# Attention scores by one 32-bit product per tile, and another place for a join in the first pass

## The edit

Keys and queries are held once, as 32-bit values, and not as two parts. The scores of a group are one 32-bit product of 96 columns, and VectorE reads them in one operation. VectorE's subtraction for a projected key or query tile is gone; the next projection waits for ScalarE's copy. The second buffer of the values in the beginning was the low part of the queries; it has memory of its own now (v_low). In the first pass ScalarE copies the transposed probabilities of tile 0 before it joins the first expert rows, where it joined them before that copy.

```diff
-        kT_both = sb("kT", [P, 2, NB, KCOLS], f32r)
-        kT = kT_both[:, 0, :, :], kT_both[:, 1, :, :]
+        kT = sb("kT", [P, NB, KCOLS])
...
-        qT = pair("qT", [P, NB, NQ, HG, QB])
+        qT = sb("qT", [P, NB, NQ, HG, QB])
+        v_low = sb("v_low", [P, VS, DM], f32r)
...
-        p_main, p_small = p_scores[:, :, 0, 0:KW], p_scores[:, :, 1, 0:KW]
+        p_tiles = p_scores[:, :, 0, 0:KW]
...
# ScalarE
-                    nc.scalar.copy(kT[0][:, b, W:KCOLS], src[:, :]).then_inc(item_hi, 1)
+                    nc.scalar.copy(kT[:, b, W:KCOLS], src[:, :]).then_inc(item_out, 1)
...
-            def a_step(g, s, last):
+            def a_step(g, s, last, joining=False):
...
+                if joining:
+                    rows_joined(g, 0, last)
+                    rows_hi(g, 0)
                 if s == 1:
                     act.wait_ge(out_mm, unit(g, 0))
                     for name in ("o0", "o1"):
...
             a_step(0, 0, False)
-            rows_joined(0, 0, False)
-            rows_hi(0, 0)
+            a_step(0, 1, False, True)
             with act.Fori(0, G - 1) as g:
-                for s in range(1, STEPS):
+                for s in range(2, STEPS):
                     a_step(g, s, False)
-                a_step(g + 1, 0, False)
-            for s in range(1, STEPS):
+                for s in range(2):
+                    a_step(g + 1, s, False)
+            for s in range(2, STEPS):
                 a_step(G - 1, s, True)
...
# VectorE
-            def item(g, half, i):
-                kind, n = ITEM[i]
-                b = half % 2
-                src = p_item[(half * NI + i) % 2]
-                dve.wait_ge(item_hi, nth(g, half, i) + 1)
-                if kind == "k":
-                    nc.vector.tensor_tensor(kT[1][:, b, W:KCOLS], src[:, :], F(kT[0])[:, b, W:KCOLS],
-                                            ALU.subtract).then_inc(item_out, 1)
...
-                            nc.vector.scalar_tensor_tensor(scores, p_small, SCALE, mask[:, 2:3, :].to_broadcast([P, 4, KW]),
-                                                           ALU.mult, ALU.add).then_inc(s_masked, 1)
-                        dve.wait_ge(s_masked, unit(g, s + 1))
-                        nc.vector.scalar_tensor_tensor(scores, p_main, SCALE, scores, ALU.mult, ALU.add
-                                                       ).then_inc(s_read, 1)
+                            nc.vector.scalar_tensor_tensor(scores, p_tiles, SCALE, mask[:, 2:3, :].to_broadcast([P, 4, KW]),
+                                                           ALU.mult, ALU.add).then_inc(s_read, 1)
...
# TensorE
-                            q_hi, q_lo = cut(qT, A, b, 4 * t + c, A, A)
                             keys = slice(j * W + i * QB, j * W + i * QB + KW)
-                            nc.tensor.matmul(p_scores[:, c, :, 0:KW], q_hi, kT_both[:, :, b, keys],
-                                             start=True, stop=False, skip_group_check=True)
-                            ins = nc.tensor.matmul(p_scores[:, c, 1, 0:KW], q_lo, kT[0][:, b, keys],
-                                                   start=False, stop=True, skip_group_check=True)
+                            ins = nc.tensor.matmul(p_scores[:, c, 0, 0:KW], qT[:, b, 4 * t + c, :, :], kT[:, b, keys],
+                                                   start=True, stop=True, skip_group_check=True)
```

More of the change, by code:

```diff
@@ L131, in build @@
         stage = sb("stage", [P, 4, 1024])
-        kT_both = sb("kT", [P, 2, NB, KCOLS], f32r)
-        kT = kT_both[:, 0, :, :], kT_both[:, 1, :, :]
+        kT = sb("kT", [P, NB, KCOLS])
         v_both = sb("v", [P, NB, 2, TB, 2, HD], f32r)
         v = v_both[:, :, 0, :, :, :], v_both[:, :, 1, :, :, :]
-        qT = pair("qT", [P, NB, NQ, HG, QB])
+        qT = sb("qT", [P, NB, NQ, HG, QB])
+        v_low = sb("v_low", [P, VS, DM], f32r)
         w_v = w_e, w_o
-        v_new = [h[:, 1, :, :, :].rearrange("p j h q -> p (j h q)").rearrange("p (s n) -> p s n", s=VS) for h in qT]
+        v_new = [qT[:, 1, :, :, :].rearrange("p j h q -> p (j h q)").rearrange("p (s n) -> p s n", s=VS).bitcast(f32r), v_low]
         ring_all = sb("ring", [P, 2 * 4 * KS + 2 * DM])
@@ L235, in build @@
         v_in = [sem("v_in0"), sem("v_in1")]
-        item_mm, item_hi, item_out = sem("item_mm"), sem("item_hi"), sem("item_out")
-        s_mm, s_masked, s_read, s_max = sem("s_mm"), sem("s_masked"), sem("s_read"), sem("s_max")
+        item_mm, item_out = sem("item_mm"), sem("item_out")
+        s_mm, s_read, s_max = sem("s_mm"), sem("s_read"), sem("s_max")
         p_exp, p_inv, p_norm = sem("p_exp"), sem("p_inv"), sem("p_norm")
@@ L505, in _ @@
             for b in range(NB):
-                nc.gpsimd.memset(F(kT[0])[:, b, 0:W], 0.0)
-                nc.gpsimd.memset(F(kT[1])[:, b, 0:W], 0.0)
+                nc.gpsimd.memset(kT[:, b, 0:W], 0.0)
                 nc.gpsimd.memset(F(v_both)[0:W, b, :, 0, 0, :], 0.0)
@@ L624, in item @@
                 if kind == "k":
-                    nc.scalar.copy(kT[0][:, b, W:KCOLS], src[:, :]).then_inc(item_hi, 1)
+                    nc.scalar.copy(kT[:, b, W:KCOLS], src[:, :]).then_inc(item_out, 1)
                 else:
-                    nc.scalar.copy(qT[0][:, b, :, n, :],
-                                   src[:, :].rearrange("p (j q) -> p j q", j=NQ)).then_inc(item_hi, 1)
+                    nc.scalar.copy(qT[:, b, :, n, :],
+                                   src[:, :].rearrange("p (j q) -> p j q", j=NQ)).then_inc(item_out, 1)
             def v_hi_half(n):
@@ L795, in _ @@
         def _(dve):
-            for signal in (s_masked, s_read, s_max, p_inv, p_norm, pt_lo, o_lo, out_acc, x_lo, y_bias):
+            for signal in (s_read, s_max, p_inv, p_norm, pt_lo, o_lo, out_acc, x_lo, y_bias):
                 dve.sem_inc(signal, FREE)
@@ L803, in link @@
                 dve.wait_ge(dve_chain, chain[0])
-            def item(g, half, i):
-                kind, n = ITEM[i]
-                b = half % 2
-                src = p_item[(half * NI + i) % 2]
-                dve.wait_ge(item_hi, nth(g, half, i) + 1)
-                if kind == "k":
-                    nc.vector.tensor_tensor(kT[1][:, b, W:KCOLS], src[:, :], F(kT[0])[:, b, W:KCOLS],
-                                            ALU.subtract).then_inc(item_out, 1)
-                else:
-                    nc.vector.tensor_tensor(qT[1][:, b, :, n, :], src[:, :].rearrange("p (j q) -> p j q", j=NQ),
-                                            F(qT[0])[:, b, :, n, :], ALU.subtract).then_inc(item_out, 1)
             def v_lo_half(n):
@@ L982, in _ @@
                 v_lo_half(n)
-            item(0, 0, 0)
             dve.wait_ge(table_mm, 1)
@@ L988, in _ @@
             nc.vector.memset(pr_zero, 0.0)
-            for i in range(1, NI):
-                item(0, 0, i)
             def add_out(g, u, last):
@@ L1020, in a_pass @@
                 for s in range(STEPS):
[L1021 to L1024, removed]
                     if s < T:
@@ L1030, in a_pass @@
                         if s % TB == 0:
-                            nc.vector.scalar_tensor_tensor(scores[:, 0:2, :], p_small[:, 0:2, :], SCALE, mask[:, 0:2, :],
+                            nc.vector.scalar_tensor_tensor(scores[:, 0:2, :], p_tiles[:, 0:2, :], SCALE, mask[:, 0:2, :],
                                                            ALU.mult, ALU.add)
-                            nc.vector.scalar_tensor_tensor(scores[:, 2:4, :], p_small[:, 2:4, :], SCALE,
+                            nc.vector.scalar_tensor_tensor(scores[:, 2:4, :], p_tiles[:, 2:4, :], SCALE,
                                                            mask[:, 2:3, :].to_broadcast([P, 2, KW]),
-                                                           ALU.mult, ALU.add).then_inc(s_masked, 1)
+                                                           ALU.mult, ALU.add).then_inc(s_read, 1)
                         else:
-                            nc.vector.scalar_tensor_tensor(scores, p_small, SCALE, mask[:, 2:3, :].to_broadcast([P, 4, KW]),
-                                                           ALU.mult, ALU.add).then_inc(s_masked, 1)
-                        dve.wait_ge(s_masked, unit(g, s + 1))
-                        nc.vector.scalar_tensor_tensor(scores, p_main, SCALE, scores, ALU.mult, ALU.add
-                                                       ).then_inc(s_read, 1)
+                            nc.vector.scalar_tensor_tensor(scores, p_tiles, SCALE, mask[:, 2:3, :].to_broadcast([P, 4, KW]),
+                                                           ALU.mult, ALU.add).then_inc(s_read, 1)
                         if light(s - 1, last):
@@ L1057, in a_pass @@
                         rows_lo(g, s, last)
-                    for half, i in mine[ahead:1]:
-                        item(g, half, i)
-                    sum_first = s > TB and not mine
+                    sum_first = s > TB and not items_in(s, last)
```

(2 more changed lines are left out.)

## What the kernel has to compute

```python
def reference(x, wq, wk, wv, wo, W_gate, b_gate, W_e, b_e):       # x: (2, 512, 512)
    xn = layernorm(x)
    # attention: 32 query heads, 8 key/value heads of 128, causal, window of 64 tokens
    q, k, v = heads(xn @ wq.T), heads(xn @ wk.T), heads(xn @ wv.T)
    s = einsum('bhgnd,bhmd->bhgnm', q, k) / sqrt(128)
    s = where(mask, s, -inf)
    o = einsum('bhgnm,bhmd->bhgnd', softmax(s), v)
    attn = o @ wo.T
    # experts: the two best of 8 by xn @ W_gate + b_gate
    y_all = relu(einsum('bsd,edh->bseh', xn, W_e) + b_e)
    return x + attn + mean_of_top_2(y_all)
```

## The kernel as it stood

| | before |
|---|---|
| median time of 3 executions | 666.15 us (665.77 to 667.99) |
| profiled execution: time, span | 667.78 us, 666.0 us |
| TensorE (PE) busy | 655.6 us (98%) |
| weight loads (PEld) busy | 560.4 us (84%) |
| VectorE (DVE) busy | 395.1 us (59%) |
| ScalarE (ACT) busy | 387.6 us (58%) |
| GpSimd (POOL) busy | 301.4 us (45%) |
| granted TensorE clock, 80 to 92, 92 to 110, 110 to 178 us | 1.00, 0.81, 1.00 |

### One profiled run, no edit

One profiled execution on the slowest core, in us unless ns is written; L12 is line 12 of the kernel. 1 busy time (PEld: TensorE's weight loads), 2 busy tenths in 40 slices (PEclk: granted clock), 3 DMA queues, 4 the chain that ended last, 5 costly groups with the idle time before them and its releaser, 6 DMA issues.

```text
span 666.0 us, 11320 instructions
## 1 busy us (share of the span) xinstructions
PE 655.6 (98%) x3516; PEld 560.4 (84%) x3516; DVE 395.1 (59%) x772; ACT 387.6 (58%) x974; POOL 301.4 (45%) x281
## 2 busy tenths in 40 slices
PE   8999989999999999999999999999999999999997
PEld 8888878888888888888888888888888888888886
DVE  6746355653776467653766467644776367644685
ACT  4562277734785357834784358735883468635743
POOL 3172164620774256720763255721763265622625
PEclk9999989999999999999999999999999999999999
DMA  8766955516483358526492458516691558516525
GB/s 294 284 254 260 268 151 150 157 30 199 132 230 68 88 177 214 146 33 213 136 218 51 101 197 211 128 31 201 156 211 39 126 185 205 122 31 202 112 67 203
DMA packets 89154, 104.60 MB, mean 157 GB/s; under 512 B 30128, under 2 KB 60848, under 8 KB 89136
## 3 DMA queue, kind: packets, MB, share of 16 engines
q1 hardware_dynamic: 83360, 89.96, 45.1%
q0 software_dynamic: 5776, 14.42, 11.2%
HBM read 77.09 MB, written 21.23 MB: 148 GB/s over the span
## 4 chain that ended last, share of the span: by engine, by line
PE 84%; DVE 6%; ACT 5%; issue 3%; DMA 1%; SPq 0%; ACTq 0%; DVEq 0%
PE p_item L1103 23%; PE p_out L1241 17%; PE p_y L1103 10%; PE p_out L1247 9%; PE p_o L1103 7%; PE p_item L1148 5%; PE p_scores L1287 5%; PE p_pt L1300 4%; PE p_scores L1289 2%; ACT w_e_hi L617 2%; DMA stage<-in_wkv 1%; DVE ring L1041 1%; ACT ring L743 1%; ACT qT_hi L627 1%; DVE nmax L1046 1%
## 5 line engine op out<-in xcount | busy, mean ns | idle before, releaser
L482 POOL TENSOR_TENSOR w_e_lo<-stage,w_e_hi 128x1024 fp32r<-128x1024 f32 x46 | 114.3, 2603 | 134.0 <-ACT w_e_hi L617 133.9
L743 ACT ACTIVATE ring<-ring,nmax 128x96 f32<-128x96 f32 x256 | 92.9, 365 | 52.5 <-DVE nmax L1046 52.2
L1103 PE MATMUL p_item<-xT_hi,w_q_hi 128*128 128x512 f32 x256 | 103.6, 405 | 0.0
L1103 PE MATMUL p_item<-xT_hi,w_q_lo 128*128 128x512 f32 x256 | 100.0, 391 | 0.0
L1103 PE MATMUL p_item<-xT_lo,w_q_hi 128*128 128x512 f32 x256 | 100.0, 390 | 0.0
L1241 PE MATMUL p_out<-w_o_hi,oT_hi 128*128 128x512 f32 x252 | 99.2, 394 | 0.0
L1241 PE MATMUL p_out<-w_o_lo,oT_hi 128*128 128x512 f32 x252 | 98.2, 390 | 0.0
L814 DVE TENSOR_TENSOR qT_lo<-p_item,qT_hi 128x512 fp32r<-128x512 f32 x64 | 44.2, 691 | 72.1 <-ACT qT_hi L627 72.1
L488 POOL TENSOR_TENSOR carry<-iota_e 128x1 f32<-128x1 f32 x69 | 17.6, 255 | 139.0 <-ACT y L766 116.6
L997 DVE TENSOR_TENSOR acc<-p_out,acc 128x512 f32<-128x512 f32 x63 | 43.2, 686 | 49.0 <-PE p_out L1247 49.0
L1247 PE MATMUL p_out<-w_o_hi,oT_lo 128*128 128x512 f32 x252 | 67.5, 389 | 0.0
(11 more groups left out here) (185 smaller groups left out, 1524.1 us busy)
## 6 DMA issues: line engine op xcount, KB each, us to landing
stage<-in_we SPq DMA_DIRECT2D x46, 512.0 KB, 4.6
stage<-in_wq SPq DMA_DIRECT2D x16, 512.0 KB, 5.4
v<-v_rows SPq DMA_DIRECT2D x32, 256.0 KB, 3.2
stage<-in_wo SPq DMA_DIRECT2D x16, 512.0 KB, 7.1
be_b<-in_be SPq DMA_DIRECT2D x23, 256.0 KB, 3.8
v_rows<-qT_hi SPq DMA_DIRECT2D x16, 256.0 KB, 2.1
v_rows<-qT_lo SPq DMA_DIRECT2D x16, 256.0 KB, 2.8
v<-v_rows SPq DMA_DIRECT2D x32, 128.0 KB, 3.1
```

What stands on the lines that cost most here:

```text
L482: nc.gpsimd.tensor_tensor(lo_ap, staged(name), F(hi_ap), ALU.subtract).then_inc(w_split, 1)
L743: e = nc.scalar.activation(pr[:, s % 2, c, :], pr[:, s % 2, c, :], ACT.Exp, bias=nmax[:, s % 2, c:c + 1], scale=1.0, accum_out=rsum[:, s % ...
L1103: ins = nc.tensor.matmul(out_ap, a, b, start=(n == 1), stop=(n == 3 * len(terms)))
```

## Forecast, written ahead of the run

The prediction took TensorE, busy for 655.6 of 666.0 us, to bound the kernel. From 666.15 us it took 1 for the scores and 4 for the first pass, giving 661.0 us, range 656.5 to 670.0.

## Timing with the edit

Run time went down by 0.88%.

| | before | after |
|---|---|---|
| median time | 666.15 us (5 executions, 665.24 to 668.56) | 660.48 us (5 executions, 660.34 to 661.60) |
| ratio, 95% interval | | 0.9912 (0.9896 to 0.9928) |
| profiled execution: time, span | 667.78 us, 666.0 us | 660.34 us, 658.6 us |

The kernel became 5.7 us (0.9%) faster. So what this one trace shows for the first pass can be up to 1.6 us more than the medians hold.

What follows compares the result with a forecast made beforehand.

Steps and rivals of the forecast that it cites:

- What the change takes off VectorE is worth nothing by itself: VectorE: one subtraction per projected tile and one of two score merges removed, worth nothing since TensorE is busy 655.6 of 666.0 us.
- The 32-bit product, taken as -1 us: Scores on TensorE: 0.21 us a head instead of 0.23, columns hidden behind the weight load; 0 to -4 us, taken as -1.
- The rival of 685 us: Scores: each 32-bit record takes 0.16 us, a head 0.32; +23 us, less 4, about 685 us; slower overall given 0.21.
- The moved join, taken as -4 us: First pass: copying before joining removes TensorE's wait; 6.2 us, with a shorter wait keeping about 2, taken as -4.
- 6.2 us: First pass: 2.9 us wait for the low part plus 0.9, 1.7 and 0.7 us lost at a lower granted clock.
- because ScalarE joined the expert rows before it copied them: First pass: the stated reason why TensorE stood 2.9 us for the low part of the transposed probabilities.

## Afterwards

### Why the prediction was right in its time, and wrong in its causes

The prediction was 661.0 us, the kernel took 660.48, inside 656.5 to 670.0. The main cause of the gain is less work in VectorE's queue ahead of one result, the low part of the transposed probabilities; with it TensorE stopped waiting for that result in each pass. Point by point:

**"What the change takes off VectorE is worth nothing by itself": this step failed.** The argument was that TensorE is busy 98% of the span. But VectorE's queue stood ahead of the low part of the transposed probabilities of the first tile, which TensorE needs in each pass. With the scores as one 32-bit product and the join (the putting together of the first expert rows on ScalarE) left in its old place the kernel took 659.47 us, against 666.13 before: the whole gain and 1.0 us more, without the moved join. With the join moved and both of VectorE's operations (the subtraction of 0.69 us, the second read of the scores of 0.56 us) put back beside the 32-bit product it took 663.52 us, and a later pass went from 73.80 back to 74.18 us. That is the term that the prediction's sum lacked: 2.7 us in medians between the moved join alone (663.19 us) and the whole change. Put back one at a time, the two cost nothing (660.47 and 660.63 us): in the changed kernel the low part was finished 1.27 us before TensorE took it up, which held either of them. With both, ScalarE's copy of the query tile also came 0.48 us later, the subtraction waited for it, and the slack was gone.

**The 32-bit product, taken as -1 us: neutral.** The pace was read rightly from the fold product in the old trace: 0.107 us a record, two records a product, 0.21 us expected and 0.22 measured. Half the columns took only 0.04 us off a group of 0.87 us, so the columns are nearly hidden, as was assumed. Of the -1 us nothing came: a step of TensorE without a wait took 7.49 us with either form, and with VectorE's work alike the product in parts took 663.19 us and the 32-bit one 663.52, with ranges that overlap. The rival of 685 us would have needed 0.32 us a head. The Trainium skill (FP8 and Floating Point Precision, TensorE Precision Notes) gives a true 32-bit product four passes through the array. The trace shows two records and two weight loads for each, and not what passes inside a record.

**The moved join, taken as -4 us: it gave 2.9 us where it stood alone (663.19 against 666.13 us), and it is not needed.** By the two profiled executions the first pass, from its first to its third transposes, shrank by 4.4 us (18.55 to 14.15): the wait of 2.9 us and the lower clock behind it went, and a wait of 0.88 us for the output weights and one of 0.43 for the next transposes took their place. The prediction counted 6.2 us for that wait and the clock behind it, and allowed for 2 coming back; 1.8 did. But the profiled execution of before, from which the 6.2 us were counted, took 1.6 us more than the median, so not all of the 4.4 us need be in the medians. The moved join is one of two cures for the same wait, and their gains do not add: with the 32-bit product and the old order the first pass is 12.98 us. The step that failed is "because ScalarE joined the expert rows before it copied them": the join was one part of a chain over ScalarE and VectorE, and shortening either end was enough. Between the kernel before and the 32-bit product with the old order the low part came 2.73 us earlier against the transposes. 0.98 of it is ScalarE's copy, as its exponentials start 2.4 us behind the first scores instead of 3.3; 1.75 is VectorE's queue between that copy and the low part (2.38 us before, 0.63 after). This split is read from the traces: no run has the old order with VectorE's operations put back beside the 32-bit product.

**The sum was right because two errors cancelled, which was luck.** The forecast was 1 (product) + 4 (join) = 5 us. In measured medians it was 2.9 us for the moved join and, on top of it, 2.7 us for VectorE's relief in the later passes, with nothing from the product. Taken in the other order it is 6.7 us for the 32-bit scores with the join in its old place, less 1.0 us for moving the join. By the records that 1.0 us is ScalarE's: moved, the join no longer fills the 0.25 + 0.72 us in which ScalarE waits for TensorE ahead of its copy, the output weights are copied 1.06 us later, and TensorE stands 0.88 us for their low part.

**The busy share misled.** The Trainium skill (Trainium Kernel Development and Optimization, Performance Expectations) warns that matmul busy time says little of how near a kernel is to its limit, as matmuls are pipelined. This case agrees: TensorE went from 98% to 99% busy while the time fell by 0.9%, and a wait that cost 0.38 us in each later pass stood in the records as 0.16 us of idle time. The period of a repeated piece of work shows such waits; the busy share does not.

### What to carry to other kernels

Before work on an engine that is "not the bottleneck" is priced at nothing, look in each repeated pass for the one result of it that the busy engine takes up late, and compare starts between the same two points of two passes or steps, not idle time. Two parts of a change that shorten the same chain do not add up: test each alone, as the second can cost what the first has made needless (here 1.0 us). Work that seems to stand in the way of a critical copy may be filling a wait; see what the engine would do in its place.

### What the runs showed of the hardware

A 32-bit product of a 128x128 stationary operand showed as two records. A record took 0.11 us with 8 columns (1.6 us for fifteen starts before, 1.7 after), 0.104 with 48 (0.83 us for eight) and 0.109 with 96 (0.87 us for eight): up to here its price hardly depends on the columns. That the weight load is what is left fits these numbers, but no run took it away.

TensorE waited 2.9 us, to 94.86 us, and its granted clock was 0.72 over 92 to 98 us and 0.71 over 98 to 104 us. A pair of score products there took 0.29 + 0.13 us against 0.16 + 0.07 later, about twice, as at the lower level of 1.2 GHz against 2.4 GHz. In the changed kernel and in all six others, with waits of at most 0.9 us at that place, the granted clock was 1.00 over 92 to 110 us, the level of 2.4 GHz.
